# Edge sum on one core: record sort in nine units of four and three tiles, counts in seven scans with their reset pattern in PSUM

**Profile.** How to read it: one execution, slowest core, us unless ns; L and a number is a source line. 1 busy time by engine, 2 the same in 40 slices (tenths; PEclk the granted TensorE clock), 3 DMA queues, 4 the chain that set the end, 5 groups by cost and what they waited for, 6 DMA issues and landing times. The chain is left out here.

```text
span 6334.8 us, 110165 instructions
## 1 busy us (share of the span) xinstructions
PE 5722.5 (90%) x27431; PEld 3490.7 (55%) x27431; DVE 4673.1 (74%) x9582; ACT 2978.2 (47%) x6634; POOL 3275.2 (52%) x3252
## 2 busy tenths in 40 slices
PE   1888888888888879999999789999999999999889
PEld 0444444444444445555555447677676767767644
DVE  7888888888888854555555468788787878878645
ACT  2666666666666643333333115455454545545322
POOL 1777777777777730000000037777676777767300
PEclk9999999999999989999999789999999999999999
DMA  6888888888888850000000266666565666656522
GB/s 216 271 273 273 274 272 272 274 269 275 275 273 274 272 186 5 6 5 5 6 5 5 82 202 190 187 188 192 181 192 181 189 186 187 193 179 191 141 77 64
DMA packets 610111, 1106.49 MB, mean 175 GB/s; under 512 B 114307, under 2 KB 387910, under 8 KB 609478
## 3 DMA queue, kind: packets, MB, share of 16 engines
q0 software_dynamic: 207360, 637.22, 33.0%
q1 hardware_dynamic: 342278, 346.09, 16.7%
q10 hardware_dynamic: 60096, 119.04, 5.9%
HBM read 942.97 MB, written 159.03 MB: 174 GB/s over the span
## 5 line engine op out<-in xcount | busy, mean ns | idle before, releaser
L1560 POOL DMA_INDIRECT sum_rows<-feat_in,sum_index x1620 | 1609.6, 994 | 2038.5 <-DMA sum_index<-in_src 1446.4
L565 POOL DMA_INDIRECT sum_terms<-x_plus_b,sum_index x1620 | 1663.9, 1027 | 500.3 <-issue 417.9
L1587 PE MATMUL sum_ps_out<-sum_part,sum_near 128*128 128x512 f32 (+1 forms) x2808 | 1257.6, 571 | 14.6 <-DMA sum_near<-feat_out 12.6
L603 PE MATMUL sum_ps<-sum_terms,sum_hot 128*128 128x512 f32 x3240 | 1002.6, 432 | 129.2 <-DVE sum_terms L777 70.9
L1712 DVE SCALAR_TENSOR_TENSOR sum_rows<-sum_rows,sum_iw,sum_high 128x256 fp32r<-128x256 f32 x1620 | 671.2, 480 | 309.1 <-ACT sum_high L1660 306.3
L1668 ACT ACTIVATE sum_part<-sum_ps_part 128x512 f32<-128x512 f32 (+1 forms) x702 | 401.1, 572 | 977.5 <-PE sum_ps_part L1577 977.1
L673 ACT ACTIVATE sum_terms<-sum_ps_h 128x512 fp32r<-128x512 f32 x812 | 484.3, 596 | 754.9 <-PE sum_ps_h L588 754.9
L603 PEld LDWEIGHTS sum_ps<-sum_terms,sum_hot 128*128 128x128 f32 x3240 | 572.4, 194 | 436.6 <-DVE sum_terms L777 238.5
L1660 ACT ACTIVATE sum_high<-sum_rows,sum_iw 128x256 fp32r<-128x256 f32 x1620 | 682.5, 496 | 264.3 <-DMA sum_rows<-feat_in,sum_index 193.1
L777 DVE SCALAR_TENSOR_TENSOR sum_terms<-sum_ps_h,sum_terms 128x512 fp32r<-128x512 f32 x812 | 554.6, 688 | 334.9 <-ACT sum_terms L673 322.9
L1577 PEld LDWEIGHTS sum_ps_part<-sum_right,sum_left 128*128 128x128 f32 x5292 | 681.9, 194 | 210.0 <-issue 149.2
(11 more groups left out here) (228 smaller groups left out, 6742.5 us busy)
## 6 DMA issues: line engine op xcount, KB each, us to landing
hot<-sum_hot SPq DMA_DIRECT2D x162, 640.0 KB, 6.2
sum_hot<-hot ACTq DMA_DIRECT2D x324, 320.0 KB
sum_near<-feat_out SPq DMA_DIRECT2D x702, 128.0 KB, 2.8
sum_attr<-in_edge_attr SPq DMA_DIRECT2D x324, 160.0 KB, 4.7
sum_terms<-x_plus_b,sum_index POOLq DMA_INDIRECT x1620
sum_rows<-feat_in,sum_index POOLq DMA_INDIRECT x1620
acc<-in_x ACTq DMA_DIRECT2D x7, 896.0 KB, 13.7
x_plus_b<-prep_high SPq DMA_DIRECT2D x7, 896.0 KB, 4.4
```

The source lines that it names most:

```text
L565: pool.indirect_dma_start(out=terms[:, r, j, 0, :, :].rearrange("p h c -> p (h c)"), out_offset=None, in_=dram["x_plus_b2"], in_offset=bas ...
L603: mm = nc.tensor.matmul(ps[:], hot[:, (u // THIRD_PAIRS) % 2, 2 * (u % THIRD_PAIRS) + j, :], terms[:, r, j, :, half, :].bitcast(F32R), sta ...
L1560: pool.indirect_dma_start(out=rows[:, r, j, :], out_offset=None, in_=dram["feat_in"], in_offset=bass.IndirectOffsetOnAxis(ap=index[:, g // ...
L1587: mm = nc.tensor.matmul(ps_out[:, k, 0:size, :].rearrange("p j n -> p (j n)"), near[:, c % WIN, k * P:(k + 1) * P], part[:, c % 2, 0:size, ...
```

**Starting point.**

| what | value |
|---|---|
| median of three runs | 6330.29 us |
| profiled execution, its own time | 6336.55 us |
| profiled execution, span | 6334.8 us |
| TensorE matmul busy | 5722.5 us (90%) |
| VectorE busy | 4673.1 us (74%) |
| ScalarE busy | 2978.2 us (47%) |
| GpSimd busy | 3275.2 us (52%) |
| gathers of the edge sum (line 565) | 1620, 1663.9 us busy |
| DMA queues | 1106.49 MB, mean 175 GB/s |

**Task.**

```python
edge_index = jnp.stack([src, dst])
x = _layernorm(x + _L0_gnn_ref(x, edge_index, edge_attr_64, ...), axis=-1)
x = _layernorm(x + _L1_gnn_ref(x, src, dst, edge_weight, edge_weight_n2, ...), axis=-1)

# _L0_gnn_ref, with the self loops appended to the edges:
e = jax.nn.relu(ea @ ee_w1 + ee_b1) @ ee_w2 + ee_b2
msg = x[src] + e
agg = jax.ops.segment_sum(msg, dst, num_segments=n)
...
# _L1_gnn_ref:
feat_in = h @ W_in + b_in
feat_out = h @ W_out + b_out
a_in = jax.ops.segment_sum(feat_in[src] * iw[:, None], dst, num_segments=N)
a_out = jax.ops.segment_sum(feat_out[dst] * ow[:, None], src, num_segments=N)
...
```

**Change tried.**

- The sort's 30 tiles are cut into nine units (three of four tiles, six of three) in place of six of five, at steps 6 to 14. The last unit is summed by TensorE at the next chunk's first step, so the copy of the records and the adding of weights move into the next chunk.
- The running count becomes seven scans: four of 8 buckets (240 elements) in step 1, then two of 8 and one of 2 buckets in step 2. Since each scan ends at a bucket's border, all of them share one reset pattern of 240 elements, which lies in PSUM instead of the 1500-element pattern in SBUF.
- `moving` goes from step 1 to step 3, the two additions of the window from steps 7 and 9 to 10 and 13 (TensorE's parts from 6 and 8 to 9 and 12), and the load of the next sort data waits for the copy of the previous to PSUM instead of for the last unit.

```diff
--- before.py
+++ after.py
@@ -49,8 +49,9 @@
 SORT_W = CT * (1 + FIELDS)
 RW = 52
 RANK_PIECES = ((0, 17), (17, 34), (34, 50))
-UNIT = 5
-UNITS = CT // UNIT
+UNIT_TILES = ((0, 4), (4, 8), (8, 12), (12, 15), (15, 18), (18, 21), (21, 24), (24, 27), (27, 30))
+UNITS, UNIT = len(UNIT_TILES), 4
+assert UNIT_TILES[-1][1] == CT
 
 
 PAIRS = CT // 2
@@ -427,7 +428,6 @@
         oh = n.sb("oh", [P, BUCKETS, CT], BF16)
         oh_t = n.sb("oh_t", [P, CT, BUCKETS], BF16)
         upto = n.sb("upto", [P, BUCKETS, CT], BF16)
-        again = n.sb("again", [P, BUCKETS, CT], BF16)
         place = n.sb("place", [P, BUCKETS, CT], BF16)
         slot = n.sb("slot", [P, 2, UNIT, P], BF16)
         fields = n.sb("fields", [P, 2, UNIT, FIELDS, BUCKETS], BF16)
@@ -449,6 +449,9 @@
         ps_put = n.ps("ps_put", [P, 512])
         put_sort = ps_put[:, 0:SORT_W]
         put_rank = ps_put[:, SORT_W:SORT_W + CT]
+
+        SCAN = 8
+        put_keep = ps_put[:, 256:256 + SCAN * CT]
         ps_rank = n.ps("ps_rank", [P, 512])
         ps_m = ps_rank
         ps_rec = n.ps("ps_rec", [P, 512])
@@ -525,7 +528,7 @@
                     c = i * 2 + q // 3
                     if q % 3 == 0:
                         if not first or q:
-                            sp.wait_ge(sort_used, c + 1)
+                            sp.wait_ge(sort_put, c)
                             sp.sem_inc(turns_sp, 1)
                         load_sort(c)
                     if q % 3 == 1 and (not first or q > 1):
@@ -607,8 +610,8 @@
                 mm.then_inc(summed, 1)
 
             def sum_ranks(c, piece):
-                if piece == 0:
-                    pe.wait_ge(upto_ready, c + 1)
+                if piece < 2:
+                    pe.wait_ge(upto_ready, c * 2 + piece + 1)
                 pe.wait_ge(rank_read, c * 3 + piece + 1)
                 if piece == 0 and (not isinstance(c, int) or c >= 2):
                     pe.wait_ge(moved_added, c * 2 - 1)
@@ -619,14 +622,15 @@
                 nc.tensor.matmul(ps_rank[:, 0:width], ones_b[:], upto[:, lo:hi, :].rearrange("p s t -> p (s t)"),
                                  start=False, stop=True).then_inc(rank_summed, 1)
 
-            def sum_unit(c, unit):
+            def sum_unit(c, k, unit):
                 if unit == 0:
                     pe.wait_ge(rec_copied, c + 1)
                 pe.wait_ge(unit_ready, c * UNITS + unit + 1)
-                for j in range(UNIT):
-                    mm = nc.tensor.matmul(ps_rec[:, 0:FIELDS * BUCKETS], slot[:, unit % 2, j, :],
-                                          fields[:, unit % 2, j].rearrange("p f s -> p (f s)"),
-                                          start=unit + j == 0, stop=unit * UNIT + j == CT - 1)
+                lo, hi = UNIT_TILES[unit]
+                for j in range(hi - lo):
+                    mm = nc.tensor.matmul(ps_rec[:, 0:FIELDS * BUCKETS], slot[:, (k + unit) % 2, j, :],
+                                          fields[:, (k + unit) % 2, j].rearrange("p f s -> p (f s)"),
+                                          start=lo + j == 0, stop=lo + j == CT - 1)
                 mm.then_inc(unit_summed, 1)
 
             def move_window(c, side, last=False):
@@ -644,12 +648,14 @@
                     sum_pair(i, u, first)
                     edge_network(i, u + 2)
                     if not first or k:
-                        if v in (6, 8):
-                            move_window(c - 1, v // 2 - 3)
+                        if v in (9, 12):
+                            move_window(c - 1, v // 3 - 3)
+                        if v == 0:
+                            sum_unit(c - 1, 1 - k, UNITS - 1)
                     if 2 <= v <= 4:
                         sum_ranks(c, v - 2)
-                    if 7 <= v <= 12:
-                        sum_unit(c, v - 7)
+                    if 7 <= v:
+                        sum_unit(c, k, v - 7)
 
             pe.sem_inc(unit_summed, 2)
             pe.wait_ge(consts, 32)
@@ -657,6 +663,7 @@
             edge_network(0, 0)
             edge_network(0, 1)
             bodies_of(pe, body)
+            sum_unit(NCH - 1, 1, UNITS - 1)
             for side in range(2):
                 move_window(NCH - 1, side, last=True)
 
@@ -721,10 +728,9 @@
                     c = i * 2 + k
                     if v == 1 and (not first or k):
                         copy_window(c - 1)
+                        copy_records(c - 1)
                     if v == 5:
                         turn_hots(c)
-                    if v == PAIRS - 1:
-                        copy_records(c)
                     relu(i, u)
                     q, at = u // THIRD_PAIRS + 1, u % THIRD_PAIRS
                     if at < 4:
@@ -739,6 +745,7 @@
             for u in range(2):
                 relu(bodies, u)
             copy_window(NCH - 1)
+            copy_records(NCH - 1)
 
         @block.vector
         def _(v):
@@ -747,12 +754,12 @@
             v.sem_inc(moved_added, 1)
             v.sem_inc(sort_used, 1)
             v.memset(one[:], 1.0)
-            v.memset(again[:], 1.0).then_inc(turns_v, 1)
+            v.memset(put_keep, 1.0).then_inc(turns_v, 1)
             v.memset(rec_at[:], 0)
             v.memset(ones_b[:], 1.0)
             v.tensor_copy(iota_b[:], iota[:])
             v.wait_ge(turns_v, 1)
-            v.memset(again[:, :, 0], 0.0)
+            v.memset(put_keep.rearrange("p (s t) -> p s t", t=CT)[:, :, 0], 0.0)
             v.wait_ge(earlier_set, 2)
             v.tensor_copy(earlier_b[:], earlier[:]).then_inc(ones_set, 1)
             v.wait_ge(ones_set, 1)
@@ -786,11 +793,14 @@
                                 put_sort[:, 0:CT].unsqueeze(1).to_broadcast([P, BUCKETS, CT]), ALU.is_equal
                                 ).then_inc(oh_ready, 1)
 
-            def count_up(c):
+            def count_up(c, part):
                 v.wait_ge(oh_ready, c + 1)
-                v.tensor_tensor_scan(upto[:].rearrange("p s t -> p (s t)"), again[:].rearrange("p s t -> p (s t)"),
-                                     oh[:].rearrange("p s t -> p (s t)"), 0.0, ALU.mult, ALU.add
-                                     ).then_inc(upto_ready, 1)
+                for lo in range(0, 4 * SCAN, SCAN) if part == 0 else range(4 * SCAN, BUCKETS, SCAN):
+                    hi = min(lo + SCAN, BUCKETS)
+                    ins = v.tensor_tensor_scan(upto[:, lo:hi, :].rearrange("p s t -> p (s t)"),
+                                               put_keep[:, 0:(hi - lo) * CT],
+                                               oh[:, lo:hi, :].rearrange("p s t -> p (s t)"), 0.0, ALU.mult, ALU.add)
+                ins.then_inc(upto_ready, 1)
 
             def read_ranks(c, piece):
                 v.wait_ge(rank_summed, c * 3 + piece + 1)
@@ -803,20 +813,21 @@
                 v.wait_ge(rank_read, c * 3 + 4)
                 v.tensor_reduce(put_rank, place[:].rearrange("p s t -> p t s"), AX, ALU.add).then_inc(rank_ready, 1)
 
-            def make_unit(c, unit):
+            def make_unit(c, k, unit):
                 if unit == 0:
                     v.wait_ge(rank_ready, c + 1)
                     v.wait_ge(oh_turned, c + 1)
                     v.tensor_copy(rank[:, bass.ds(c * CT, CT)], put_rank)
                 v.wait_ge(unit_summed, c * UNITS + unit + 1)
-                tiles = slice(unit * UNIT, (unit + 1) * UNIT)
-                v.tensor_tensor(slot[:, unit % 2], iota_b[:].unsqueeze(1).to_broadcast([P, UNIT, P]),
-                                put_rank[:, tiles].unsqueeze(2).to_broadcast([P, UNIT, P]),
+                lo, hi = UNIT_TILES[unit]
+                tiles, size = slice(lo, hi), hi - lo
+                v.tensor_tensor(slot[:, (k + unit) % 2, 0:size], iota_b[:].unsqueeze(1).to_broadcast([P, size, P]),
+                                put_rank[:, tiles].unsqueeze(2).to_broadcast([P, size, P]),
                                 ALU.is_equal)
-                v.tensor_tensor(fields[:, unit % 2],
-                                oh_t[:, tiles, :].unsqueeze(2).to_broadcast([P, UNIT, FIELDS, BUCKETS]),
+                v.tensor_tensor(fields[:, (k + unit) % 2, 0:size],
+                                oh_t[:, tiles, :].unsqueeze(2).to_broadcast([P, size, FIELDS, BUCKETS]),
                                 put_sort[:, CT:].rearrange("p (t f) -> p t f", f=FIELDS)[:, tiles, :].unsqueeze(3)
-                                .to_broadcast([P, UNIT, FIELDS, BUCKETS]), ALU.mult).then_inc(unit_ready, 1)
+                                .to_broadcast([P, size, FIELDS, BUCKETS]), ALU.mult).then_inc(unit_ready, 1)
                 if unit == UNITS - 1:
                     v.wait_ge(unit_ready, c * UNITS + UNITS)
                     v.sem_inc(sort_used, 1)
@@ -850,20 +861,20 @@
                     low_parts(i, u + 1)
                     if step == 0:
                         bucket_hots(c)
-                    elif step == 1:
-                        count_up(c)
-                        if not first or k:
```

(20 more changed lines are left out.)

**Outcome.** Change in run time: -0.93%.

The changed kernel takes 6272.41 us (median of 4 runs, 6267.71 to 6274.13) against 6329.76 us for the kernel before in the same comparison: a ratio of 0.9907, 95% interval 0.9895 to 0.9919, some 57 us. Forecast were 6210 us and at least 6190, at most 6255.

The account below looks back on a forecast made before the run. The prediction took GpSimd's gathers in the edge sum to set the pace, with VectorE able to follow. From 6330 us it took 128 us for the scan's hold and added back 8, giving 6210 us, range 6190 to 6255 (8 in 10).

Parts of the forecast that it names:

- GpSimd sets the pace, and the scan stretches one gather per chunk: Edge sum: the scan with SBUF operands holds one GpSimd gather per chunk (3.69 us); ending this saves 128 us.
- VectorE can follow at 37.5 us a chunk: VectorE waits 6.1 us a chunk; shorter period takes 2.4, added units and scans perhaps 1, so some 2.7 us stay.
- Units of four and three stay below the 2.5 us of two gathers: VectorE's steps with units: a unit of five took about 2.7 us; smaller units come below two gathers' 2.5 us.
- I give back 8 us: Some chunks may still run out of ring where the ranks and the reduction stand together; 8 us added back.
- The way to the other side: Short PSUM scans still hold GpSimd or run slower; VectorE paces at about 40.4 us a chunk, 6350 us; slower: chance 0.04.

**Why the prediction missed the size of the gain.**

The main cause of the measured outcome has two parts. The change removed a hold of VectorE's scan on GpSimd's gathers worth 132.1 us (1663.9 to 1531.8 us busy for the 1620 gathers, which pace the edge sum). It gave 64.3 us of it back as idle time before the same gathers (500.3 to 564.6 us), since it put ScalarE's copy of the old chunk's records ahead of a ReLU, behind a wait for a sum that TensorE only does in the new chunk. With just these two swapped, so that the ReLU goes first, the kernel took 6201.25 us against 6268.46 us for the change as made, and the idle time was back at 497.3 us. With the measured 132 and 64 us in place of 128 and 8 the prediction's sum gives 6262 us; what makes the other 10 us up to 6272 is open.

- **GpSimd sets the pace, and the scan stretches one gather per chunk; worth 128 us.** Right: 132.1 us. Between 1200 and 2000 us the longest gather went from 3984 to 957 ns, and with the count rewritten alone, units and copy as before, the mean gather was already 948 ns.
- **VectorE can follow at 37.5 us a chunk, since it has 6.1 us of waiting and needs 3.4 of them.** Right as a statement on load: its added work was 1.3 us a chunk (scans 186.4 for 167.3 us, slots and fields 752.0 for 705.9 us, over 51 chunks) where 1 was said. With the copy of the records moved behind the ReLU of step 2 VectorE was 92% busy, the gathers kept 1.250 us each, and VectorE's waits for ScalarE and others before its low parts were 149.9 us over some 51 chunks, 2.9 us a chunk, where 2.7 was said.
- **Units of four and three stay below the 2.5 us of two gathers.** Right: 2.30 and 1.91 us. They seem to matter more than was said: with the count rewritten and all else as before, units of five included, the idle time was 556.8 us and the ratio 0.9876. There the six steps with units took 17.77 us against 15.0 for the gathers of six pairs. That the spreading brings in the second half of the gain is read from this trace; no run changed the units alone.
- **"I give back 8 us", at the steps of the ranks and the reduction.** This is the step that failed. The give-back was 64 us, eight times as much, and its cause was at another place: the border of two chunks. The 8 us were said from VectorE's load and the ring, with no row behind them. The late gathers do show beside the ranks' steps, but the cause lies 11 us before them. The prediction's sum left out ScalarE, at 47% busy the least suspect engine, though the diff moves one of its instructions from the last step of a chunk to step 1 of the next and the sum that it waits for to TensorE's step 0. The wait before the copy went from 1.05 to 2.6 us a chunk, and a ReLU, VectorE's low part (2.93 us of waiting) and TensorE's pair (1.90 us) stood behind it.
- **The way to the other side** (scans from PSUM hold or run slowly, 40.4 us a chunk) did not come: the mean scan (six of 240 elements and one of 60) took 581 ns with the pattern in PSUM and 583 ns with it in SBUF, and a chunk of the changed kernel takes 30 x (1449.2 + 534.4) / 1533 = 38.8 us.

**What to carry to other kernels.**

An engine that runs in order passes its waits on to all that stands behind them, which cost 67 us here: when a change moves an instruction across a step, look up at what time its input is made on the other engine, and put what others wait for ahead of it, however idle the engine is on average. Where GpSimd issues gathers all the time, look for a gather several times the length of the others and for the VectorE instruction that lies across it; one operand moved to PSUM and the scan cut in pieces took 132 us here, and the pieces alone 82. When one pace-setter is relieved, check each step against the new pace, not the sum over the chunk: six steps in a row of 2.69 to 3.30 us ran a ring of six pairs dry at 2.50 us a step.

**What the runs showed of the hardware.**

- Seven short scans from SBUF hold the gathers far less than one long one of about the same total: 187.0 us of short scans in 51 chunks stretched the 1620 gathers by 50 us in all, while 167.3 us of long ones stretched them by 132 us. The traces show how: every held gather (54 with the long scan, 125 with the short ones) ends 0.75 to 0.77 us after the end of one scan, as the gather from 1225.89 to 1229.58 does after the scan that ends at 1228.82. It is held until the scan under way ends and then runs on, with the short ones also beside the next scan. So a short scan added at most 0.46 us to a gather, the long one up to 3.05 us. What in the chip makes it so was not tried.
- An fp32 pattern read from PSUM made the scan no slower than a bf16 one read from SBUF (581 and 583 ns for the mean of the seven). Place and type changed together.
